# Negated row maxima added to the scores by four 32-row array tiles in one pass

### Which function is being tuned?

```python
h = group_norm(x, norm_w, norm_b)                        # 32 groups
qkv = einsum('oc,bcl->bol', qkv_w, h.reshape(B, C, L)) + qkv_b[None, :, None]
q, k, v = ...                                            # 8 heads, L = 1024, 64 channels
attn = softmax(einsum('bnqd,bnkd->bnqk', q, k) * 64 ** -0.5, axis=-1)
h = einsum('bnqk,bnkd->bnqd', attn, v)
out = einsum('oc,bcl->bol', proj_w, h) + proj_b[None, :, None] + x
```

### What was edited?

The two passes that add the negated maxima of the two key tiles become one pass of four 32-row array tiles, one for each head and key tile, into the four PSUM banks of the two score buffers. It opens the sums (`start=True`), stands ahead of the block's first `max_tile`, and waits for the exponentials of both key tiles of the block before. The rows of maxima stand at four partitions (0, 32, 64, 96) in place of two, so that four DMAs in place of two carry them there.

```diff
--- before.py
+++ after.py
@@ -69,6 +69,7 @@
     assert D == 64 and HALF == 512 and CT == 4 and LT == 8 and PAIRS == CT and T % 2 == 0
 
     BLOCKS = 8
+    ROW = 32
 
     K0, K1, Q0, Q1, V0, V1, O0, O1 = range(8)
 
@@ -301,8 +302,8 @@
 
                 wait_passed(s_mcols, t.at(2, qh + 1))
                 cols = slice(qh * HALF, (qh + 1) * HALF)
-                for h in range(2):
-                    sp.dma_start(m_rows[D * h : D * h + 1, cols], neg_cols[qh][:, h, :]).then_inc(s_mrows[qh], 16)
+                for row in range(4):
+                    sp.dma_start(m_rows[ROW * row : ROW * row + 1, cols], neg_cols[qh][:, row % 2, :]).then_inc(s_mrows[qh], 16)
 
             def sum_columns(t, qh):
 
@@ -437,25 +438,31 @@
                                    k_hi[par][r, kh * HALF : (kh + 1) * HALF], start=True, stop=True)
                 mm.then_inc(s_max, 1)
 
+            def shifts(t, u):
+
+                qh, kt = divmod(u, LT)
+                if kt == 0:
+                    pe.wait_ge(s_mrows[qh], t.at(64, 128))
+                pe.wait_ge(s_exp, t.at(2 * LT, u + 2))
+                cols = slice(qh * HALF, (qh + 1) * HALF)
+                for row in range(4):
+                    r = slice(ROW * row, ROW * row + ROW)
+                    pe.matmul(score[row // 2][:, row % 2, :], m_weights[r, :], m_rows[r, cols], start=True, stop=False)
+
             def scores(t, par, u):
 
                 qh, kt = divmod(u, LT)
                 if u == 0:
                     pe.wait_ge(s_qklo, t.at(4, 6))
-                if kt == 0:
-                    pe.wait_ge(s_mrows[qh], t.at(32, 64))
-                pe.wait_ge(s_exp, t.at(2 * LT, u + 1))
                 cols = slice(qh * HALF, (qh + 1) * HALF)
                 keys = slice(kt * P, (kt + 1) * P)
                 half_rows = (slice(0, D), slice(D, P))
                 for h, r in enumerate(half_rows):
-                    pe.matmul(score[u % 2][:, h, :], k_hi[par][r, keys], q_hi[par][r, cols], start=True, stop=False)
+                    pe.matmul(score[u % 2][:, h, :], k_hi[par][r, keys], q_hi[par][r, cols], start=False, stop=False)
                 for h, r in enumerate(half_rows):
                     pe.matmul(score[u % 2][:, h, :], k_hi[par][r, keys], q_lo[par][r, cols], start=False, stop=False)
                 for h, r in enumerate(half_rows):
-                    pe.matmul(score[u % 2][:, h, :], k_lo[par][r, keys], q_hi[par][r, cols], start=False, stop=False)
-                for h, r in enumerate(half_rows):
-                    mm = pe.matmul(score[u % 2][:, h, :], m_weights[r, :], m_rows[r, cols], start=False, stop=True)
+                    mm = pe.matmul(score[u % 2][:, h, :], k_lo[par][r, keys], q_hi[par][r, cols], start=False, stop=True)
                 mm.then_inc(s_full, 1)
 
             def values(t, par, u):
@@ -492,6 +499,9 @@
                     u = 2 * b
                     n = t.at(2 * LT, MAXES_AHEAD + 2 * b)
                     measured = b < 3 or qkv
+                    if b == 0 and t.loop is None and t.k == 0:
+                        pe.wait_ge(s_maxed, MAXES_AHEAD)
+                    shifts(t, u)
                     step = 2 + 2 * b
                     if step < 8:
                         of_max = (par, 1, step)
@@ -682,10 +692,10 @@
             link(dve.memset(minus_half[:], -0.5))
             link(dve.memset(m_rows[:], 0.0))
             link(dve.memset(m_weights[:], 0.0))
-            for h in range(2):
-                link(dve.memset(m_weights[D * h : D * h + 1, :], M_SCALE))
+            for row in range(4):
+                link(dve.memset(m_weights[ROW * row : ROW * row + 1, :], M_SCALE))
             for i in range(2):
-                dve.sem_inc(s_mrows[i], 32)
+                dve.sem_inc(s_mrows[i], 64)
             dve.wait_ge(s_setup_in, 16 * 6)
 
             def statistics(m, x_tiles_in):
@@ -812,7 +822,7 @@
                 dve.wait_ge(s_maxed, t.at(16, 8 * qh + 8))
                 dve.tensor_tensor(neg_both[:], neg_max[qh][:, 0], neg_max[qh][:, 1], ALU.min).then_inc(s_mboth, 1)
                 dve.wait_ge(s_mboth, t.at(2, qh + 1))
-                dve.wait_ge(s_mrows[qh], t.at(32, 32))
+                dve.wait_ge(s_mrows[qh], t.at(64, 64))
                 dve.tensor_scalar(neg_cols[qh][:], neg_both[:], 1.0 / M_SCALE, None, ALU.mult).then_inc(s_mcols, 1)
 
             def inverses(t, qh):
```

### What does the profiler show before the change?

How to read it: one execution, slowest core, us unless ns; L and a number is a source line. 1 busy time by engine, 2 the same in 40 slices (tenths; PEclk the granted TensorE clock), 3 DMA queues, 4 the chain that set the end, 5 groups by cost and what they waited for, 6 DMA issues and landing times.

```text
span 4021.1 us, 71083 instructions
## 1 busy us (share of the span) xinstructions
PE 3709.8 (92%) x25900; PEld 1571.3 (39%) x25900; DVE 2479.5 (62%) x2438; ACT 1899.3 (47%) x2257; POOL 2651.8 (66%) x1279
## 2 busy tenths in 40 slices
PE   2999999999999999999999999999999999999997
PEld 1444434334344344343343443443433434444442
DVE  7556666656666666666566666666665666665552
ACT  1454444444444444544445444444444444545453
POOL 1476666666666666666666667666666667777665
PEclk9999999999999999999999999999999999999998
DMA  2000111111111111111111111111111111110102
GB/s 85 14 22 20 43 35 30 39 41 30 35 38 35 36 30 43 36 30 37 42 30 35 39 36 35 30 43 36 30 36 42 30 36 43 30 43 25 30 28 69
DMA packets 181611, 146.02 MB, mean 36 GB/s; under 512 B 121056, under 2 KB 121312, under 8 KB 181216
## 3 DMA queue, kind: packets, MB, share of 16 engines
q1 hardware_dynamic: 181216, 140.99, 11.9%
HBM read 106.05 MB, written 34.08 MB: 35 GB/s over the span
## 4 chain that ended last, share of the span: by engine, by line
PE 58%; issue 16%; DVE 13%; POOL 6%; ACT 5%; DMA 0%; ACTq 0%; POOLq 0%; DVEq 0%; SPq 0%
PE pv L470 14%; DVE neg_max L808 7%; PE side L397 7%; PE side L399 6%; PE side L398 6%; PE maxes L436 6%; PE score L458 3%; PE score L452 3%; PE score L454 3%; PE score L456 3%; POOL key_sums_all L913 3%; ACT prob_all L609 3%; PE side L409 2%; PE side L410 2%; PE side L411 2%
## 5 line engine op out<-in xcount | busy, mean ns | idle before, releaser
L913 POOL TENSOR_TENSOR key_sums_all<-key_sums_all,prob_all 128x1024 f32<-128x1024 f32 x768 | 1860.8, 2423 | 887.7 <-ACT prob_all L609 850.7
L808 DVE TENSOR_REDUCE neg_max<-maxes 128x2 f32<-128x1024 f32 x1018 | 1246.0, 1224 | 980.5 <-PE maxes L436 970.8
L609 ACT ACTIVATE prob_all<-score,exp_bias 128x1024 f32<-128x1024 f32 x1024 | 1086.8, 1111 | 810.6 <-PE score L458 801.3
L470 PE MATMUL pv<-prob_all,v 128*64 128x512 f32 x4096 | 986.9, 603 | 2.9 <-ACT o_raw L614 2.9
L436 PE MATMUL maxes<-k_hi,q_hi 64*128 64x512 f16 x2036 | 406.4, 395 | 208.8 <-DVE neg_max L808 207.1
L910 POOL TENSOR_TENSOR key_sums_all<-prob_all 128x1024 f32<-128x1024 f32 x128 | 300.8, 2350 | 396.2 <-ACT prob_all L609 395.9
L470 PEld LDWEIGHTS pv<-prob_all,v 128*64 128x64 f32 x4096 | 259.9, 136 | 479.8 <-issue 471.5
L588 ACT ACTIVATE qk_full<-side,qk_bias,qk_scale 128x512 f32<-128x512 f32 x254 | 197.5, 778 | 465.8 <-PE side L399 465.8
L436 PEld LDWEIGHTS maxes<-k_hi,q_hi 64*128 64x128 f16 x2036 | 115.4, 109 | 748.0 <-DVE neg_max L808 301.1
L452 PE MATMUL score<-q_hi,k_hi 64*128 64x512 f16 x2048 | 390.5, 377 | 1.3 <-DMA m_rows<-neg_cols 1.3
L454 PE MATMUL score<-q_lo,k_hi 64*128 64x512 f16 x2048 | 390.3, 377 | 0.0
(11 more groups left out here) (108 smaller groups left out, 4184.2 us busy)
## 6 DMA issues: line engine op xcount, KB each, us to landing
denom<-inverse_sums SPq DMA_DIRECT2D x256, 128.0 KB, 3.0
x_res<-in_x SPq DMA_DIRECT2D x128, 256.0 KB, 3.2
out_y<-y_tile SPq DMA_DIRECT2D x128, 256.0 KB, 2.1
x_norm<-in_x SPq DMA_DIRECT2D x58, 512.0 KB, 3.5
m_rows<-neg_cols SPq DMA_DIRECT2D x256, 1.0 KB, 2.0
z_cols<-z_rows SPq DMA_DIRECT2D x256, 2.0 KB, 2.0
prob_all<-in_L_conv_qkv_w SPq DMA_DIRECT2D x3, 1024.0 KB, 12.2
o_hi<-in_x SPq DMA_DIRECT2D x4, 512.0 KB, 4.9
```

The costliest lines, as they stand in the source:

```text
L470: mm = pe.matmul(pv[D * h : D * h + D, :], v[par][:, kt, D * h : D * h + D], prob[u % SLOTS][:, h, :], start=(kt == 0), stop=(kt == LT - 1))
L609: act.activation(prob[u % SLOTS], score[u % 2][:], ACT.Exp, bias=exp_bias[:, 0:1], scale=SCALE).then_inc(s_exp, 1)
L808: dve.tensor_reduce(neg_max[qh][:, kh, :, j], bank[:], AX_X, ALU.max, negate=True).then_inc(s_maxed, 1)
L913: pool.tensor_tensor(acc, acc, prob[u % SLOTS], ALU.add).then_inc(s_pool, 1)
```

### What were the times without the change?

| | before |
|---|---|
| median of 3 runs | 4023.32 us (4022.71 to 4023.63) |
| the profiled execution's own time | 4022.88 us |
| its span | 4021.1 us |
| mean granted TensorE clock | 0.996 |
| TensorE matmul busy | 3709.8 us (92%) |
| TensorE weight loads busy | 1571.3 us (39%) |
| VectorE busy | 2479.5 us (62%) |
| ScalarE busy | 1899.3 us (47%) |
| GpSimd busy | 2651.8 us (66%) |

### What did the forecast say?

TensorE was taken to set the pace, with second max tiles waiting for VectorE's reductions. A gain of 0.24 us against 0.30 us for the new pass loses 0.06 us in 340 blocks, 20 us: 4043 us, between 4005 and 4095.

### Faster or slower?

Run time went up by 1.4%.

The changed kernel takes 4077.86 us (median of 4 runs, 4072.93 to 4082.63) against 4023.02 us before (4 runs, 4020.26 to 4023.63): 54.8 us more, a ratio of 1.0138 with a 95% interval of 1.012 to 1.0155.

A forecast was written before the change was run, and what follows sets the result against it.

The forecast's parts named there:

- the mechanism between the two max tiles: Inside each block, the second max tile can't start before VectorE has reduced the first; its buffer is free after 1.73 us.
- Of the 0.43 us removed, 0.24 us is gained.: Between the max tiles, blocks without a wait: two passes removed, 0.24 us gained, 0.19 us becomes a wait for VectorE.
- The new pass costs 0.22 us side by side, and 0.30 us with the change of shape.: Ahead of the first max tile: 0.22 us if four tiles run side by side, some 0.09 us per switch, 0.30 us in all.
- A net loss of 0.06 us in 340 blocks.: In the 340 of 512 blocks whose second max tile doesn't already wait: 0.06 us lost each, 20 us.
- In the 173 waiting blocks the new pass and the removed ones both vanish in the wait.: Blocks whose second max tile already waits for a VectorE late with other work: new and removed passes change nothing.
- The strongest way to the other side: Free switch, pass under 0.2 us: each of 340 blocks gains 0.04 us, about 4009 us; chance 0.2 for faster by over 0.2%.

The follow-up runs named there:

- two 64-row passes ahead: Changed kernel with two passes of two 64-row tiles ahead of the first max tile, in place of one of four 32-row tiles: 4088.96 us, ratio 1.0160.

### Why was the prediction partly right?

The prediction was slower, 4043 us, with 4005 to 4095 us as its range; measured were 4077.9 us. The direction held, and so did the mechanism between the two max tiles (the tiles of row maxima, two in each block); the loss was 55 us where 20 us were forecast, because the new pass was priced too low, a path over another engine was not seen, and a wait that was taken as free cost clock.

The main cause: the two removed passes stood where TensorE soon has to wait for VectorE, and the pass that replaces them stands ahead of that, delays all that hangs on the block's first scores, and costs half as much again as an ordinary pass. In a block without a late VectorE the two passes took 0.43 us away, of which 0.24 us was gained (1.97 us between the max tiles became 1.73 us, the reduction's time), while the new pass cost 0.33 us and the wait made the step to the next pass 0.03 us longer. That is a loss of 0.12 us in about 340 blocks, 41 us. With VectorE's reductions halved in both kernels, so that in these blocks nothing waits there, the max tiles stand 1.54 us apart and the same change makes the kernel 9.6 us faster (3916.2 against 3925.9 us); some 18 us of that turn are the clock's, which is told below.

Point by point:

- *Of the 0.43 us removed, 0.24 us is gained.* Right to the hundredth in the blocks without a long wait.
- *The new pass costs 0.22 us side by side, and 0.30 us with the change of shape.* The four tiles do run side by side: issued twice, the pass takes 0.22 us more. With the change of shape it took 0.33 us, and a max tile that has waited gives way after 0.34 us in place of 0.31 us, which the sum did not have. The Trainium skill, in "TensorEngine Tiling (Array Packing)", section "Key Properties", says that a change of the tiling mode, unlike a change of tile, drains TensorE. The trace agrees: a pass of 32-row tiles is followed by one of 64-row tiles after 0.33 us, where passes of 64-row tiles follow each other after 0.22 to 0.24 us.
- *A net loss of 0.06 us in 340 blocks.* This is the term that was mis-sized: 0.12 us, so 41 us in place of 20 us. The pass and the step behind the max tile were each 0.03 us dearer than the sum had it, and that doubled the net.
- *In the 173 waiting blocks the new pass and the removed ones both vanish in the wait.* Here the step failed. Their median is unchanged (8.32 and 8.31 us), but the wait before the second max tile of block 3 became longer, 1.87 us for 1.77 us (medians), and in the changed kernel the granted clock fell from 2.4 to 1.2 GHz 11 times between 300 and 3,600 us, nine times behind such a wait, at 1.6 us each: 18 us that the sum had at nothing. Before the change it never fell there. With the pass moved behind the first max tile in block 3 alone, the kernel took 4059.3 us, 18.6 us less, with two such stretches left and a median block 3 of the same length.
- *The strongest way to the other side, a free switch and a pass under 0.2 us,* did not occur: 0.33 us.

A second limit, unseen in the prediction, gives the same loss in six of the eight blocks. The second max tiles of blocks 3, 6 and 0 come a fixed time (medians of 9.36, 9.72 and 8.13 us, before the change and after it) behind the first exponential of the block before; from block 5 to 6 that path can be followed by way of GpSimd's additions and VectorE. The new pass delays that exponential from 1.39 to 1.50 us after the start of the block. So in the pairs of blocks 2 and 3, 5 and 6, and 7 and 0, 0.11 us are lost even where VectorE's reductions are short: with halved reductions each of these pairs is still 0.11 us longer (medians), and only blocks 1 and 4 gain, 0.10 us each. The reduction's wait is thus the one limit in blocks 1 and 4 alone. The pass placed behind the first max tile in every block cured the free blocks, those without a late VectorE (7.26 us, against 7.25 us before), but brought the exponential to 1.61 us and the clock to 13 falls: 4077.9 us, nothing gained.

Blocks 1 and 4 and the three pairs of blocks lose some 0.11 us each, together 0.57 us (mean) in each pair of heads, without the clock. Over the 56 pairs of heads in the middle of the span that is 32 us, and the 11 falls of the clock are 18 us: 50 us, where the trace shows 49.8 us (3416.3 us before, 3466.2 us after). The first four pairs of heads and the set-up add 4.3 us, the last four and the end 0.8 us. The 41 us of 340 blocks count the same loss a little too high.

### What carries over to other kernels?

A pass is worth what the wait behind it leaves of it: before counting a removed pass as gain, work out from the rows when the next buffer of that stretch comes free, and whether another engine's chain starts inside the stretch. A pass in another tile shape is charged for the change as well, here 0.11 us for a pass of 0.22 us, so collect passes of one shape behind each other. And where TensorE waits, a wait that looks free can cost clock: compare the granted clock of the two traces as well as the waits.

### What did the runs show of the hardware?

The falls of the clock were not expected in a kernel whose TensorE is 92% busy. By the median wait in block 3, and the number of stretches at half clock (1.2 GHz granted in place of 2.4) between 300 and 3,600 us, the runs stand so:

| kernel | median wait in block 3 | stretches at half clock |
|---|---|---|
| before, half reductions | 1.24 us | 1 |
| after, half reductions | 1.56 us | 0 |
| pass twice | 1.65 us | 0 |
| pass moved in block 3 alone | 1.76 us | 2 |
| before | 1.77 us | 0 |
| two 64-row passes ahead | 1.78 us | 1 |
| after | 1.87 us | 11 |
| pass moved in all blocks | 1.99 us | 13 |

The one fall with half reductions stands behind a wait of 2.01 us in a block 0. Most blocks with such a wait show no fall, in any kernel, and what singles out the few that do stays open. The runs of the changed kernel also lie further apart (4072.9 to 4082.6 us) than those of the kernel with the pass moved in block 3 (4058.8 to 4060.8 us).
